# Two float32r parts of q and k in 48 rows per head, scores in row halves, sums over values in two column halves

**Profiler page.** One profiled execution on the slowest core, in us unless ns is written; L12 is line 12 of the kernel. 1 busy time (PEld: TensorE's weight loads), 2 busy tenths in 40 slices (PEclk: granted clock), 3 DMA queues, 4 the chain that ended last, 5 costly groups with the idle time before them and its releaser, 6 DMA issues. The chain is left out here.

```text
span 3720.8 us, 59887 instructions
## 1 busy us (share of the span) xinstructions
PE 3322.3 (89%) x20946; PEld 1853.6 (50%) x21026; DVE 2474.7 (67%) x4221; ACT 1680.8 (45%) x2668; POOL 1562.4 (42%) x1396
## 2 busy tenths in 40 slices
PE   8989999999999998999869956868788997999995
PEld 3322222222455454554545546634465476888884
DVE  3679999996666426666542267977786844565664
ACT  2247777776444433444213345511464213444444
POOL 3232222222788704888426604144563332323231
PEclk9989999999999999999969977889899998999997
DMA  8832322222012072111432241354553113443433
GB/s 207 226 114 70 77 72 66 66 66 71 26 46 84 13 237 80 51 46 53 140 102 86 86 157 54 141 144 110 150 171 107 46 35 119 107 128 102 127 100 102
DMA packets 314146, 370.69 MB, mean 100 GB/s; under 512 B 56434, under 2 KB 244868, under 8 KB 312900
## 3 DMA queue, kind: packets, MB, share of 16 engines
q1 hardware_dynamic: 268436, 304.79, 26.1%
q0 software_dynamic: 34592, 54.08, 7.3%
q10 hardware_dynamic: 10896, 8.92, 0.8%
HBM read 227.76 MB, written 127.27 MB: 95 GB/s over the span
## 5 line engine op out<-in xcount | busy, mean ns | idle before, releaser
L719 DVE TENSOR_REDUCE heads_mx<-modulated_ring 128x1 f32<-128x512 f32 x976 | 628.0, 683 | 36.8 <-PE modulated_ring L636 30.9
L709 ACT ACTIVATE modulated_probs<-modulated_scores 128x1024 f32<-128x1024 f32 x512 | 496.1, 1021 | 143.8 <-PE modulated_scores L657 143.7
L1183 POOL TENSOR_TENSOR causal_total<-causal_total,causal_probs 128x1024 f32<-128x1024 f32 x96 | 229.6, 2392 | 53.0 <-ACT causal_probs L1090 44.7
L1183 POOL TENSOR_TENSOR meta_total<-meta_total,meta_probs 128x1024 f32<-128x1024 f32 x96 | 229.6, 2392 | 52.8 <-ACT meta_probs L1090 44.5
L3549 POOL DMA_INDIRECT scratch_acc<-expert_y,expert_idx x64 | 100.7, 1573 | 358.0 <-DVE expert_y L3681 337.0
L1112 DVE TENSOR_REDUCE meta_mx<-meta_maxima 128x2 f32<-128x1024 f32 x120 | 146.8, 1223 | 108.6 <-PE meta_maxima L975 108.6
L1112 DVE TENSOR_REDUCE causal_mx<-causal_maxima 128x2 f32<-128x1024 f32 x120 | 146.8, 1223 | 108.0 <-PE causal_maxima L975 108.0
L3590 PE MATMUL expert_bank<-expert_x_high,expert_w_high 128*128 128x512 f32 x512 | 202.2, 395 | 3.7 <-DVEq L65 2.2
L3590 PE MATMUL expert_bank<-expert_x_low,expert_w_high 128*128 128x512 f32 x512 | 200.6, 392 | 0.0
L3590 PE MATMUL expert_bank<-expert_x_high,expert_w_low 128*128 128x512 f32 x512 | 200.4, 391 | 0.0
L1090 ACT ACTIVATE causal_probs<-causal_scores 128x1024 f32<-128x1024 f32 x128 | 125.3, 1024 | 140.2 <-PE causal_scores L1003 134.1
(11 more groups left out here) (591 smaller groups left out, 8211.2 us busy)
## 6 DMA issues: line engine op xcount, KB each, us to landing
scratch_v<-proj_v SPq DMA_DIRECT2D x8, 1024.0 KB, 6.6
ahead_ctx<-scratch_ctx SPq DMA_DIRECT2D x16, 512.0 KB, 5.5
scratch_M<-steps_snap SPq DMA_DIRECT2D x16, 512.0 KB, 3.1
chunk_raw_v<-scratch_v SPq DMA_DIRECT2D x64, 128.0 KB, 2.8
chunk_mem<-scratch_M SPq DMA_DIRECT2D x32, 256.0 KB, 3.0
first_wgu<-x_WgT SPq DMA_DIRECT2D x8, 1024.0 KB, 4.9
first_wgu<-x_WuT SPq DMA_DIRECT2D x8, 1024.0 KB, 7.0
first_wd<-x_WdT SPq DMA_DIRECT2D x8, 1024.0 KB, 5.6
```

Source lines behind the costliest of these rows:

```text
L709: nc.scalar.activation(probs[u % NPROBS][i][:], sc[i][:], ACT.Exp, scale=SCALE).then_inc(s_exp, 1)
L719: V.tensor_reduce(mx[h % 2][:, x // 2, 1 - j % 2, j // 2, x % 2:x % 2 + 1], ring[bank_of["max", 4 * m + j]][:], AX.X, ALU.max).then_inc(s_ ...
L1183: G.tensor_tensor(total[g % 2][:], total[g % 2][:], probs[u % NPROBS][:], ALU.add).then_inc(s_add, 1)
```

**Old kernel.**

| | before |
|---|---|
| median of 3 runs (lowest, highest) | 3719.9 us (3712.08, 3720.89) |
| profiled execution, time and span | 3722.59 us, 3720.8 us |
| granted TensorE clock, mean | 0.946 |
| TensorE matmul, busy | 3322.3 us (89%) |
| VectorE, busy | 2474.7 us (67%) |
| ScalarE, busy | 1680.8 us (45%) |
| GpSimd, busy | 1562.4 us (42%) |
| L719 VectorE row maxima, busy, idle before | 628.0 us, 36.8 us |
| L709 ScalarE exponential, busy, idle before | 496.1 us, 143.8 us |

**Computes.**

```python
q = (hidden_states @ Wq + bq).reshape(b, s, NH, HD).transpose(0, 2, 1, 3)
k = (hidden_states @ Wk + bk).reshape(b, s, NH, HD).transpose(0, 2, 1, 3)
v = (hidden_states @ Wv + bv).reshape(b, s, NH, HD).transpose(0, 2, 1, 3)
scores = jnp.einsum('bhqd,bhkd->bhqk', q, k) / jnp.sqrt(jnp.asarray(HD, q.dtype))
mod = jax.nn.sigmoid(hidden_states @ cg_W + cg_b + (cons_vec @ am_W + am_b))
scores = scores * mod.transpose(0, 2, 1)[..., None]
probs = jax.nn.softmax(scores, axis=-1)
ctx = jnp.einsum('bhqk,bhkd->bhqd', probs, v).transpose(0, 2, 1, 3).reshape(b, s, h)
```

**Modification.** q and k are split into two float32r parts in place of three bf16 ones. Three products of parts, in 48 rows, take the place of six in 96, so that a head needs 64 rows with the shift, and two heads share the 128 rows. A score matmul takes 64 rows in place of 128. The order of TensorE's work in a unit is new: half of the value sums (256 queries), the turn if there is one, two maxima, two scores; then the other half. The constant rows of k are copied by DMA from the first slot. The scratch of each of q and k holds two float32 parts where it held three bf16 ones.

```diff
-        part = {x: st.sb(x + "_part", [P, KD, n, CH], BF16) for x, n in PARTS.items()}
-        rest = {x: [st.sb(f"{x}_rest{m}", [P, CH]) for m in range(KD)] for x in PARTS}
+        part = {x: st.sb(x + "_part", [P, KD, 2, CH], F32R) for x in PARTS}
...
-                    pe.wait_ge(s_heads, 16 * 25)
+                    pe.wait_ge(s_heads, 16 * HEAD_LOADS)
...
-                        dve_s.wait(act, ("k_rest", c - 1, m))
-                    act_s.done(nc.scalar.activation(full["k"][:, m, :], bank_of(("k", c, m))[:], ACT.Identity, bias=bias["k"][:, m:m + 1]), ("k", c, m))
-                    act_s.wait(act, ("k", c, m))
                     if c and m == 0:
                         stored["k"].wait(act, c - 1)
-                    act_s.done(nc.scalar.activation(part["k"][:, m, 0, :], full["k"][:, m, :], ACT.Copy), ("k_high", c, m))
+                    act_s.done(nc.scalar.activation(part["k"][:, m, 0, :], bank_of(("k", c, m))[:], ACT.Identity, bias=bias["k"][:, m:m + 1]), ("k_high", c, m))
...
-            def split(kind, c):
+            def lower_parts(c):
                 for m in range(KD):
-                    act_s.wait(dve, (kind + "_high", c, m))
-                    if c:
-                        dve_s.wait(dve, (kind + "_low", c - 1, m))
-                    dve_s.done(V.tensor_tensor(rest[kind][m][:], full[kind][:, m, :], part[kind][:, m, 0, :], ALU.subtract), (kind + "_rest", c, m))
+                    act_s.wait(dve, ("q_high", c, m))
+                    if c and m == 0:
+                        stored["q"].wait(dve, c - 1)
+                    dve_s.done(V.tensor_tensor(part["q"][:, m, 1, :], q_full[:, m, :], part["q"][:, m, 0, :].bitcast(F32), ALU.subtract), ("q_low", c, m))
                 for m in range(KD):
+                    act_s.wait(dve, ("k_high", c, m))
                     if c and m == 0:
-                        stored[kind].wait(dve, c - 1)
-                    dve_s.wait(dve, (kind + "_rest", c, m))
-                    dve_s.done(V.tensor_copy(part[kind][:, m, 1, :], rest[kind][m][:]), (kind + "_middle", c, m))
-                for m in range(KD):
-                    dve_s.wait(dve, (kind + "_middle", c, m))
-                    dve_s.done(V.tensor_tensor(part[kind][:, m, 2, :], rest[kind][m][:], part[kind][:, m, 1, :], ALU.subtract), (kind + "_low", c, m))
+                        stored["k"].wait(dve, c - 1)
+                    dve_s.done(V.scalar_tensor_tensor(part["k"][:, m, 1, :], bank_of(("k", c, m))[:], bias["k"][:, m:m + 1], part["k"][:, m, 0, :].bitcast(F32),
+                                                      ALU.add, ALU.subtract), ("k", c, m))
...
+SHIFT_ROWS = (slice(48, 64), slice(112, 128))
+product_rows = lambda j: slice(64 * (j % 2), 64 * (j % 2) + 48)
...
-QUERY_PARTS, KEY_PARTS = (0, 1, 2, 0, 1, 0), (0, 0, 0, 1, 1, 2)
+QUERY_PARTS, KEY_PARTS, HEAD_LOADS = (0, 1, 0), (0, 0, 1), 13
 
 
 def load_heads(eng, to, parts, numbers, g, sem):
 
     for e in range(2):
-        rows_at = (0, 16, 32, 48, 64, 80) if e == 0 else (64, 80, 96, 112, 0, 16)
-        for at, n in zip(rows_at, numbers):
-            heads = parts[n, g * 64:(g + 1) * 64, :].rearrange("(jj e r) n -> e r jj n", e=2, r=HD16)[e]
-            eng.dma_start(to[at:at + HD16, 2 * e:2 * e + 2, :], heads).then_inc(sem, 16)
+        for n, x in enumerate(numbers):
+            at = 64 * e + HD16 * n
+            eng.dma_start(to[at:at + HD16, :, :].bitcast(F32), parts[x, g * 64:(g + 1) * 64, :].rearrange("(jj e r) n -> e r jj n", e=2, r=HD16)[e]).then_inc(sem, 16)
...
+            users += [("turn", turns[u])] if u in turns else []
             users += [("max", 4 * (u + AHEAD) + x) for x in range(4)] * (u + AHEAD < UNITS)
-            users += [("turn", turns[u])] if u in turns else []
...
             for g in range(1, SLOTS):
                 load(g)
+                for r in SHIFT_ROWS:
+                    sp.dma_start(ks[g][r].bitcast(F32), ks[0][r].bitcast(F32)).then_inc(s_const[g], 16)
...
-                    nc.tensor.matmul(ring[bank_of["max", 4 * m + j]][:], qs[s][first(j), place(j), t * P:(t + 1) * P],
-                                     ks[s][first(j), place(j), keys * CH:(keys + 1) * CH], start=True, stop=True).then_inc(s_max, 1)
+                    nc.tensor.matmul(ring[bank_of["max", 4 * m + j]][:], qs[s][product_rows(j), j // 2, t * P:(t + 1) * P],
+                                     ks[s][product_rows(j), j // 2, keys * CH:(keys + 1) * CH], start=True, stop=True).then_inc(s_max, 1)
...
-                    o = place(2 * i + x)
-                    last = nc.tensor.matmul(sc[i][:, x, :], ks[s][:, o, t * P:(t + 1) * P], qs[s][:, o, half * CH:(half + 1) * CH], start=True, stop=True)
+                    r = slice(64 * x, 64 * x + 64)
+                    last = nc.tensor.matmul(sc[i][:, x, :], ks[s][r, i, t * P:(t + 1) * P], qs[s][r, i, half * CH:(half + 1) * CH], start=True, stop=True)
                 last.then_inc(s_sc, 1)
 
-            def values(u):
+            def values(u, part):
                 g, h, half, t = split(u)
-                pe.wait_ge(s_exp, 2 * u + 2)
-                if t == 0 and h:
-                    pe.wait_ge(s_got, h)
+                cols = slice(part * CH // 2, (part + 1) * CH // 2)
+                if part == 0:
+                    pe.wait_ge(s_exp, 2 * u + 2)
+                    if t == 0 and h:
+                        pe.wait_ge(s_got, h)
                 for j in range(Q):
-                    last = nc.tensor.matmul(acc[32 * j:32 * j + 32, :], vs[g % SLOTS][:, t, j, :], probs[u % NPROBS][j // 2][:, j % 2, :],
-                                            start=(t == 0), stop=(t == KT - 1))
-                last.then_inc(s_val, 1)
+                    last = nc.tensor.matmul(acc[32 * j:32 * j + 32, cols], vs[g % SLOTS][:, t, j, :], probs[u % NPROBS][j // 2][:, j % 2, cols],
+                                            start=(t == 0 and part == 0), stop=(t == KT - 1 and part == 1))
+                if part == 1:
+                    last.then_inc(s_val, 1)
 
             for u in range(UNITS):
-                if u + AHEAD < UNITS:
-                    maxima(u + AHEAD, 0)
-                if u >= LAG:
-                    values(u - LAG)
-                if u + AHEAD < UNITS:
-                    maxima(u + AHEAD, 1)
-                if u in turns:
-                    turn_shift(turns[u])
-                for i in range(2):
-                    scores(u, i)
+                for part in range(2):
+                    if u >= LAG:
+                        values(u - LAG, part)
+                    if part == 0 and u in turns:
+                        turn_shift(turns[u])
+                    if u + AHEAD < UNITS:
+                        maxima(u + AHEAD, part)
+                    scores(u, part)
             for u in range(UNITS - LAG, UNITS):
-                values(u)
+                for part in range(2):
+                    values(u, part)
...
-            projected(pool)
-            for s in range(1, SLOTS):
-                fill_shift_rows(nc, pool, ks[s], s_const[s])
...
-            for e, r in ((1, slice(32, 64)), (0, slice(96, 128))):
+            for r in SHIFT_ROWS:
...
-        scr["heads16"] = {"q": sb("heads16_q", [P, 4, T], BF16), "k": sb("heads16_k", [P, 4, T], BF16), "v": sb("heads16_v", [P, KT, 4, 32]),
+        scr["heads16"] = {"q": sb("heads16_q", [P, 2, T], F32R), "k": sb("heads16_k", [P, 2, T], F32R), "v": sb("heads16_v", [P, KT, 4, 32]),
...
-    scr = {n + "_part": d(n + "_part", (c, *by_head), BF16) for n, c in (("q", 3), ("k", 3))}
+    scr = {n + "_part": d(n + "_part", (2, *by_head)) for n in ("q", "k")}
```

More of the change, by code:

```diff
@@ L213, in project_hidden @@
         GROUPS, WIDE, QT = 4, P // 4, CH // 4
-        PARTS = {"q": 3, "k": 3}
+        PARTS = ("q", "k")
         WHOLE = ("q2", "k2")
@@ L225, in project_hidden @@
         mod = [st.sb(f"mod{j}", [P, KD, CH]) for j in range(2)]
-        full = {x: st.sb(x + "_full", [P, KD, CH]) for x in PARTS}
+        q_full = st.sb("q_full", [P, KD, CH])
         whole = {x: [st.sb(f"{x}_whole{j}", [P, KD, CH]) for j in range(2)] for x in WHOLE}
-        part = {x: st.sb(x + "_part", [P, KD, n, CH], BF16) for x, n in PARTS.items()}
-        rest = {x: [st.sb(f"{x}_rest{m}", [P, CH]) for m in range(KD)] for x in PARTS}
+        part = {x: st.sb(x + "_part", [P, KD, 2, CH], F32R) for x in PARTS}
         v1, v2 = st.sb("v1", [P, TT, H16, 32]), st.sb("v2", [P, TT, D])
@@ L245, in project_hidden @@
         for c in range(NCH):
-            act_names += [("q_high", c, 0), ("q_high", c, 1)] + [(x, c, m) for m in range(KD) for x in ("k", "k_high")]
+            act_names += [("q_high", c, 0), ("q_high", c, 1)] + [("k_high", c, m) for m in range(KD)]
             act_names += [("gate", c + 1, 0) if c < LAST_CHUNK else ("turn", 0, 0)] + [(x, c, m) for x in WHOLE for m in range(KD)]
```

(70 more changed lines are left out.)

**Predicted.** The prediction took VectorE's row maxima to bound the attention loop. Its terms, -5 and -5 us at the start, -3 at the loop's end and +3 at the turns, summed to -10 us: 3710 us, range 3688 to 3730 us.

**After the run.** New time over old: 1.0153, so slower.

The changed kernel took 3777.3 us (median of 4 runs, 3767.64 to 3782.32) against 3720.4 us before: a ratio of 1.0153 with a 95% interval of 1.0133 to 1.0173. It is slower by 57 us where 10 us less were forecast. The profiled execution took 3767.6 us, its span is 3765.9 us.

The account below looks back on a forecast made before the run.

Parts of the forecast that it names:

- VectorE sets the pace, and faster scores fall into TensorE's waiting time: Attention loop: VectorE busy 193.90 of 200 us; pairing brings four score matmuls from 1.03 towards 0.6 us, within TensorE's waits.
- The loop can give back at most its idle VectorE; the change leaves the rest: Attention loop: at most the 6.1 us of idle VectorE per 200 us can be gained; every row-maximum reduction stays.
- The strongest way to a slower kernel: Loop turns: the turn holds VectorE over 1 us per half, +17 us, 3737 us; slower by over 0.3% had chance 0.16.
- The turn ahead of the maxima costs 4 to 9 us: Loop turns: VectorE idles 0.3 us more on 30 halves, +4 to +9 us, +3 us after shorter scores.
- 13 loads in place of 25 save 5 us twice at the start: Start: TensorE's 5.2 us wait behind ScalarE's loads and the second group's 7.0 us maxima wait each shrink about 5 us.
- 3 us at the end of the loop: End of the attention loop, without maxima: finishing faster gives about 3 us.
- Splits saved on VectorE and ScalarE are off the path: Each chunk's splits: four VectorE passes and one ScalarE pass saved, off the projections' path, which TensorE's float32 matmuls fill.

**Why the prediction was wrong.**

The main cause of the measured outcome is the rate at which a group's loads are handed to the DMA queues, ahead of a small DMA that TensorE needs soon. The change halves the number of head loads per group (12 of 128 KB for q and k in place of 24 of 64 KB) and keeps the bytes. SyncE issues them in 5.8 us in place of about 11. The DMA engines move them no faster: about 143 GB/s from the first issue to 16 us behind it, against 150 GB/s in the kernel before. But before the change the engines were busy for 0.56 of that time, and a load landed within 2.3 us (median), so they kept up with SyncE. Now they are busy for 0.96 of it, and a load of q lands after 7.3 us: a backlog stands. The two small DMAs that lay the next half's shift into q (the placing) are issued at the end of that burst. They land up to 11.1 us after issue in place of 4.0 at most. TensorE waited for them 14 times, 31.1 us in all, where it never had before.

A lower clock followed the long waits. After the eight from 2.29 to 4.65 us the granted clock was 0.57 to 0.86 of full speed over the next 12 us, and VectorE, which sets the pace, was busy for 6.3 to 9.1 of them. After the six from 0.67 to 1.85 us the clock stayed at 1.00 and VectorE was busy for 10.3 to 10.9 us. By these figures the low clock cost VectorE about 24 us (an estimate: eight times the 10.6 us of the undisturbed stretches, less the 60.6 us of the eight disturbed ones); with the 31 us of waiting that is about the 56 us that the loop lost.

Three kernels show the cause. With each load cut in two the time was 3717.3 us, without loads from the fourth group on 3719.4 us, and with the large loads spread at two per unit 3710.5 us, against 3777.3 us changed and about 3719 us before. None of the three had a wait for the placing. Cutting by head, which keeps the 4 KB rows, gave 3718.9 us, so row length does not count; the kernel with spread loads keeps them at 128 KB, so their size does not count by itself.

The load of v (512 KB) belongs to the burst. In the changed kernel it was issued 0.5 to 2.1 us ahead of the placing in 12 of the 13 groups loaded in the loop; in the kernel before it came 0.5 to 3.3 us behind, and in those with loads cut by columns or spread 3.6 us or more behind. In the one group left it came 0.05 us behind the placing, and TensorE still waited 2.58 us, so the loads of q and k are enough for a wait. How much v adds in the others no run separates.

The Trainium skill says in "DMA: Bandwidth & Descriptors", section "Queues, rings and completion order", that each DMA engine goes round between the queues it has work for, packet by packet. By that rule alone a small DMA on GpSimd's queue would not have to wait for SyncE's whole backlog. The trace shows that it did wait: of a placing issued at 477.89 us no packet moved before 484 us, while SyncE's queue kept the engines full, and the scores behind it started at 487.56. Whether its work had reached the engines by then, or was held before them, the trace does not show. The Trainium skill also says in "Perfetto Trace Analysis", section "DMA Optimizations", that batching small transfers into larger ones, as 2 KB into 4 KB, can raise throughput. In this kernel it did not: rows of 4 KB in loads of 128 KB moved at about the rate of rows of 2 KB in loads of 64 KB (143 against 150 GB/s), and halving the number of loads cost 57 us.

Point by point:

- "VectorE sets the pace, and faster scores fall into TensorE's waiting time": right. With cut loads a half lasts 21.54 us against 21.56 before, though four score matmuls (1.03 us together) are now two pairs of about 0.4 us each. That is above the 0.6 us forecast for the four, and made no difference.
- "The loop can give back at most its idle VectorE; the change leaves the rest": this is the step that failed. It bounded the gain, and asked of the new loads only what fewer issues save at the start. That the same bytes in half the issues stand ahead of a small DMA with a deadline was not asked, and it cost 56 us in 30 halves: a half went from 21.56 to 23.44 us, with 14 waits of TensorE for which the forecast had no term. The strongest way to a slower kernel was sought at the turn, in the wrong place.
- "The turn ahead of the maxima costs 4 to 9 us": the idle time was read rightly and its worth wrongly. VectorE idles 0.92 us there against 0.47 (0.78 had been forecast), but with cut loads a half is no longer for it: 3 us had been forecast over the loop, and 30 halves took 0.6 us less. Part of the balance is that all 976 row maxima took 616.6 us busy against 628.0; why they follow one another more closely stays open. Moving the turn behind the unit's second maxima cost 13.6 us with cut loads (3730.9 against 3717.3 us), as ScalarE then idled 1.98 us for the turn that it copies ahead of its exponentials. With large loads it gave 3783.0 against 3777.3 us, which is within the spread of the runs.
- "13 loads in place of 25 save 5 us twice at the start": too high, and the two waits named hardly moved. ScalarE's gap went from 19.3 to 15.3 us, and the trace ends it with the store of v, so it was not issuing alone. TensorE then waited 6.2 us in place of 5.2, for another releaser, and the wait for the second group's loads went from 7.0 to 6.8 us. Still the first placing came at 235.8 us against 241.6. With the turn ahead of the maxima, the three traces with 12 large loads for q and k at the start have it at 233.2 to 237.4 us, and the two with 24 at 241.0 and 243.2 us: some 6 us in place of 10. In the times this gain shows only in the kernel with spread loads. The one without loads from the fourth group on starts in the same way and took 3719.4 us.
- "3 us at the end of the loop": not there, 45.4 against 45.7 us.
- "Splits saved on VectorE and ScalarE are off the path": nothing contradicts it. No run separates it from the loads at the start.

So the parts of the change meant for the engines come to about nothing in the loop, the start gives some microseconds in the traces, and the burst of loads costs all that the kernel lost. The kernel with spread loads took 3710.5 us, the forecast's own figure of 3710, but not by its terms. In its trace the first placing came 8.4 us earlier than before, where 10 us had been forecast for the start, the loop took 0.6 us less in place of 3 more, and the end 0.4 us less in place of 3.

**What to carry to other kernels.**

When a change makes loads fewer and larger, look for the small DMA with a deadline that is issued in the same stretch: compare the rate of issue (here 1.5 MB in 5.8 us, about 270 GB/s) with the rate at which such loads drain (about 145 GB/s), and its landing time with the slack of whoever waits. Large loads that are needed late should be spread over the time there is; that was the fastest form here (3710.5 us). Before an instruction is moved on one engine, look where the in-order engine that consumes it has its copy.

**What the runs showed of the hardware.**

- A group's loads, of 16 partitions each, and v behind them moved at 150 GB/s when 24 loads asked for q and k (410.87 to 426.30 us before) and at 143 GB/s when 12 did (472.15 to 488.40 us after), with the DMA engines busy for 0.56 and 0.96 of the time. Issuing twice as fast did not bring the group in sooner. The load of v behind them landed in 10.5 us in place of 4.2 (medians).
- A small DMA on GpSimd's queue, issued at 381.46 us behind a full SyncE queue, moved no packet from 382 to 390 us and 0.13 MB in the next microsecond. With loads cut in two, one issued at 504.10 us moved its packets from 505 to 507 us.
- The share of busy DMA engines said nothing of the harm: 0.38 in the slow kernel and 0.41 in the fastest one, at 61 and 73 GB/s.
- A wait of 2.58 us on TensorE was followed by a granted clock of 0.79 and 0.64 in the next two windows of 3 us. A wait of 2.29 us (to 714.52 us) was followed by 0.50, that is 1.2 GHz, from 715 to 724 us, although TensorE was busy throughout. Over 14 waits, 31.1 us of waiting stood for 56 us of loop.
- Float32r pairs of 48 rows for the maxima lasted 0.50 to 0.54 us against 0.39 for bf16 pairs of 64 rows, and their weight loads 189 ns against 93 on average; neither reached the pace of the loop.
